# A one carried in each sorted row, so that two biases become rows of their weights

### Which function is being tuned?

```python
def ffn(x, gate_W, gate_b, W1, b1, g1, be1, W2, b2, g2, be2):
    xf = x.reshape(BN, D)                                 # D = 256
    scores = xf @ gate_W + gate_b                         # 4 experts
    top, idx = top_k(scores, 2); weights = softmax(top)
    def expert(...):
        h = relu(layernorm(xf @ w1 + bb1) * gg1 + bbe1)
        return layernorm(h @ w2 + bb2) * gg2 + bbe2
    return xf + sum(weights * expert_out[idx])

x = x + 0.5 * ffn(layernorm(x), ...)
x = x + attention(layernorm(x), Wq, Wkv, Wo)
x = x + 0.5 * ffn(layernorm(x), ...)
```

### Which lines change?

Each row now carries a one in its first place, then its 256 values, then the four facts. The matmuls still read the first 256 places: the one and 255 values. Since the values sum to zero, the last is minus the sum of the others, so the last row of the gate's weights and of W1 is subtracted from the other 255, and the bias takes the row that meets the one. The bias matmuls of gate and first product go.

```diff
-    ROW, CW, CS, CM, CI = 264, D, D + 2, D + 3, D + 4
+    ROW, CX, CW, CS, CM, CI = 264, 1, D + 1, D + 3, D + 4, D + 5
...
-        bias = sb("bias", [BROWS, 4, D], bf16)
+        bias = sb("bias", [BROWS, 2, D], bf16)
...
-            load("w1_loaded", st_w1.rearrange("p (a n) -> p a n", n=D), W1.rearrange("e (c p) n -> p (e c) n", p=P))
+            v = st_w1.rearrange("p (e c n) -> p e c n", e=NEXP, c=C)
+            load("w1_loaded", v[0:1, :, 0, :], b1.rearrange("(o e) n -> o e n", o=1))
+            load("w1_loaded", v[1:P, :, 0, :], W1[:, 0:P - 1, :].rearrange("e p n -> p e n"))
+            load("w1_loaded", v[:, :, 1, :], W1[:, P - 1:D - 1, :].rearrange("e p n -> p e n"))
+            load("w1_loaded", last_w1, W1[:, D - 1:D, :].rearrange("e o n -> o e n").broadcast_to([P, NEXP, D]))
...
+                for m in range(2, 4):
+                    step(eng.memset(rowt[m][:, :, 0:CX], 1.0))
...
-                    ins = eng.activation(dst[:, t, 0:D], src[:, t, :], ACT.Identity, bias=rneg[k][i % 2][:, t:t + 1],
+                    ins = eng.activation(dst[:, t, o:o + D], src[:, t, :], ACT.Identity, bias=rneg[k][i % 2][:, t:t + 1],
...
+                step(eng.tensor_tensor(gw[:, 1, :], gw[:, 1, :], last_gw, ALU.subtract))
+                step(eng.memset(last_gw[0:1, :], 0.0))
+                step(eng.tensor_tensor(gw[:, 0, :], gw[:, 0, :], last_gw, ALU.subtract))
...
-                    eng.wait_ge(sem["w1_loaded"], 16)
+                    eng.wait_ge(sem["w1_loaded"], 16 * NW1)
+                    v = st_w1.rearrange("p (e c n) -> p e c n", e=NEXP, c=C)
+                    step(eng.tensor_tensor(v[:, :, 1, :], v[:, :, 1, :], last_w1, ALU.subtract))
+                    step(eng.memset(last_w1[0:1, :, :], 0.0))
+                    step(eng.tensor_tensor(v[:, :, 0, :], v[:, :, 0, :], last_w1, ALU.subtract))
                     centre(0, st_w1)
...
-                        eng.matmul(v, src[:, c, t * P:(t + 1) * P], gw[:, c, :], start=(c == 0), stop=False)
-                    mm = eng.matmul(v, rows_of[:, 0, :], bias[:, 3, 0:NEXP], start=False, stop=True)
+                        mm = eng.matmul(v, src[:, c, t * P:(t + 1) * P], gw[:, c, :], start=(c == 0), stop=(c == C - 1))
...
-                            products(v, lambda a, c: xbt[a][:, (2 * c + b) * P:(2 * c + b + 1) * P],
-                                     lambda w, c: expert_of(w1[w], e, c), True)
-                            mm = eng.matmul(v, rows(e), bias[:, 0, :], start=False, stop=True)
+                            mm = products(v, lambda a, c: xbt[a][:, (2 * c + b) * P:(2 * c + b + 1) * P],
+                                          lambda w, c: expert_of(w1[w], e, c), False)
```

More of the change, by code:

```diff
@@ L295, in macaron_kernel @@
         st_qkv, st_wo = kf[1][:, 0:3 * C * D], kf[1][:, 3 * C * D:4 * C * D]
-        st_g = gw[:, :, :].rearrange("p c n -> p (c n)")
-        st_b = space[0:BROWS, 0:4 * D].rearrange("p (m n) -> p m n", m=4)
-        bpart = space[0:BROWS, 4 * D:6 * D].bitcast(bf16).rearrange("p (m n) -> p m n", m=4)
+        last_w1 = kf[1][:, 4 * C * D:4 * C * D + NEXP * D].rearrange("p (e n) -> p e n", e=NEXP)
+        last_gw = ot[:, 4 * NEXP * C + NEXP:4 * NEXP * C + 2 * NEXP]
+        st_b = space[0:BROWS, 0:2 * D].rearrange("p (m n) -> p m n", m=2)
+        bpart = space[0:BROWS, 2 * D:3 * D].bitcast(bf16).rearrange("p (m n) -> p m n", m=2)
         rowsum = ot[:, 0:2 * NEXP * C].rearrange("p (m n) -> p m n", m=2)
-        bsum = ot[0:BROWS, 2 * NEXP * C:2 * NEXP * C + 2]
+        bsum = ot[0:BROWS, 2 * NEXP * C:2 * NEXP * C + 1]
         expert_row = ot[0:BROWS, 4 * NEXP * C:4 * NEXP * C + NEXP]
@@ L417, in macaron_kernel @@
         late_rank, tail_rank = [bank[:, m, 0:(T + 1) * NPAIR] for m in (6, 7)]
-        NSMALL = 1 + 9 + 3
+        NSMALL = 4 + 6
+        NW1 = 4
         NREST = 4
-        NPOOL_FIRST = 5
-        NPOOL_A0 = NPOOL_FIRST + 23
+        NPOOL_FIRST = 7
+        NPOOL_A0 = NPOOL_FIRST + 25
         NPOOL = NPOOL_A0 + 23
         NDVE_BIAS = 1
-        NDVE_SMALL = NDVE_BIAS + 14
-        NDVE_W1 = NDVE_SMALL + 3
+        NDVE_SMALL = NDVE_BIAS + 17
+        NDVE_W1 = NDVE_SMALL + 6
         NDVE_W2 = NDVE_W1 + 3
@@ L439, in _ @@
                 load(f"x_loaded_{i}", xin[i][:, :, :], seq_rows(x, i))
-            load("small_loaded", st_g.rearrange("p (c n) -> p c n", c=C), gate_W.rearrange("(c p) n -> p c n", p=P))
+            load("small_loaded", gw[0:1, 0, :], gate_b.rearrange("(o n) -> o n", o=1))
+            load("small_loaded", gw[1:P, 0, :], gate_W[0:P - 1, :])
+            load("small_loaded", gw[:, 1, :], gate_W[P - 1:D - 1, :])
+            load("small_loaded", last_gw, gate_W[D - 1:D, :].broadcast_to([P, NEXP]))
             eng.wait_ge(sem["dve_setup"], NDVE_BIAS)
-            for m, b in enumerate((b1, b2, be1)):
+            for m, b in enumerate((b2, be1)):
                 for r in range(3):
                     load("small_loaded", st_b[r * BSTEP:r * BSTEP + NEXP, m, :], b)
-            for r in range(3):
-                load("small_loaded", st_b[r * BSTEP:r * BSTEP + 1, 3, 0:NEXP], gate_b.rearrange("(o n) -> o n", o=1))
-            load("w1_loaded", st_w1.rearrange("p (a n) -> p a n", n=D), W1.rearrange("e (c p) n -> p (e c) n", p=P))
+            v = st_w1.rearrange("p (e c n) -> p e c n", e=NEXP, c=C)
[3 more added lines that the diff above has]
+            load("w1_loaded", last_w1, W1[:, D - 1:D, :].rearrange("e o n -> o e n").broadcast_to([P, NEXP, D]))
             load("weights_loaded", st_w2.rearrange("p (a n) -> p a n", n=D), W2.rearrange("e (c p) n -> p (e c) n", p=P))
@@ L574, in _ @@
             step(eng.memset(fill[:, CI:CI + 1].bitcast(i32), FAR))
+            for m in range(2):
+                step(eng.memset(rowt[m][:, :, 0:CX], 1.0))
             assert cp[0] == NPOOL_FIRST
@@ L793, in _, with normed @@
                           fill[:, :].unsqueeze(1).broadcast_to([P, NEMPTY, ROW])).then_inc(sem["empty_stored"], 16)
-            def normed(k, i, src, dst, tiles=range(T)):
+            def normed(k, i, src, dst, tiles=range(T), o=0):
                 eng.wait_ge(sem[f"ln_neg_{k}"], at(f"ln_neg_{k}", i))
                 for t in tiles:
-                    ins = eng.activation(dst[:, t, 0:D], src[:, t, :], ACT.Identity, bias=rneg[k][i % 2][:, t:t + 1],
+                    ins = eng.activation(dst[:, t, o:o + D], src[:, t, :], ACT.Identity, bias=rneg[k][i % 2][:, t:t + 1],
                                          scale=rstd[k][i % 2][:, t:t + 1])
@@ L819, in rows_normed @@
                 eng.wait_ge(sem[f"rows_sorted_{k}{m}"], at(f"rows_sorted_{k}{m}", i // NROWT[k] - 1))
-                normed(k, i, src, rowt[m], tiles)
+                normed(k, i, src, rowt[m], tiles, CX)
             def a0_turned(i):
@@ L870, in ffn @@
                     for b in range(2):
-                        ins = eng.activation(acc[m % NACC][:, b, :], xb[m % NXB][:, b, 0:D], ACT.Identity,
+                        ins = eng.activation(acc[m % NACC][:, b, :], xb[m % NXB][:, b, CX:CX + D], ACT.Identity,
                                              bias=xb[m % NXB][:, b, CM:CM + 1], scale=xb[m % NXB][:, b, CS:CS + 1])
@@ L999, in small_setup @@
                 eng.wait_ge(sem["pool_setup"], NPOOL_FIRST)
-                step(eng.tensor_reduce(bsum[:, :], st_b[:, 0:2, :], AX.X, ALU.add))
+                step(eng.tensor_tensor(gw[:, 1, :], gw[:, 1, :], last_gw, ALU.subtract))
+                step(eng.memset(last_gw[0:1, :], 0.0))
+                step(eng.tensor_tensor(gw[:, 0, :], gw[:, 0, :], last_gw, ALU.subtract))
+                step(eng.tensor_reduce(bsum[:, :], st_b[:, 0:1, :], AX.X, ALU.add))
                 step(eng.tensor_scalar(bsum[:, :], bsum[:, :], -1.0 / D, None, ALU.mult))
-                step(eng.tensor_tensor(st_b[:, 0:2, :], st_b[:, 0:2, :],
-                                       bsum[:, :].unsqueeze(2).broadcast_to([BROWS, 2, D]), ALU.add))
+                step(eng.tensor_tensor(st_b[:, 0, :], st_b[:, 0, :], bsum[:, :].broadcast_to([BROWS, D]), ALU.add))
                 for r in range(3):
@@ L1472, in ffn @@
                                            is_transpose=True)
-                                mm = eng.matmul(v, bias[:, 2, c * P:(c + 1) * P], rows(held[m][b][j]), start=False,
+                                mm = eng.matmul(v, bias[:, 1, c * P:(c + 1) * P], rows(held[m][b][j]), start=False,
                                                 stop=True)
@@ L1485, in ffn @@
                                      lambda w, c: expert_of(w2[w], e, c), True)
-                            mm = eng.matmul(v, rows(e), bias[:, 1, :], start=False, stop=True)
+                            mm = eng.matmul(v, rows(e), bias[:, 0, :], start=False, stop=True)
                         mm.then_inc(sem["z_ready"], 1)
```

### What does the profiler show before the change?

How to read it: one execution, slowest core, us unless ns; L and a number is a source line. 1 busy time by engine, 2 the same in 40 slices (tenths; PEclk the granted TensorE clock), 3 DMA queues, 4 the chain that set the end, 5 groups by cost and what they waited for, 6 DMA issues and landing times.

```text
span 1905.4 us, 44411 instructions
## 1 busy us (share of the span) xinstructions
PE 1613.6 (85%) x13288; PEld 1216.4 (64%) x13288; DVE 1331.5 (70%) x3549; ACT 1128.1 (59%) x2795; POOL 1057.0 (55%) x1709
## 2 busy tenths in 40 slices
PE   4464999999458899999999999999998839999995
PEld 4464899999344455555555555555554438999994
DVE  6764788888527567677777677777767346888885
ACT  2341678767235666666666666666665515666663
POOL 5775577777523344444554445544453334777775
PEclk9999999999768999999999999999999859999997
DMA  6233122221077755557655566455661021222210
GB/s 203 93 118 108 42 63 63 62 62 50 30 122 112 123 95 91 108 99 127 108 98 108 100 127 107 99 108 100 115 107 42 29 99 45 64 63 65 60 54 20
DMA packets 147647, 166.11 MB, mean 87 GB/s; under 512 B 16310, under 2 KB 138204, under 8 KB 147422
## 3 DMA queue, kind: packets, MB, share of 16 engines
q1 hardware_dynamic: 133774, 128.37, 33.9%
q0 software_dynamic: 12864, 34.10, 5.7%
q10 hardware_dynamic: 784, 0.81, 0.1%
HBM read 100.75 MB, written 63.25 MB: 86 GB/s over the span
## 4 chain that ended last, share of the span: by engine, by line
PE 66%; DVE 9%; issue 7%; ACT 6%; POOL 6%; DMA 3%; SPq 1%; DVEq 0%; POOLq 0%; ACTq 0%
PE bank L1386 25%; PE bank L1546 9%; PE bank L1530 6%; PE bank L1510 5%; PE bank L1574 5%; ACT space L908 4%; PE bank L1471 3%; DVE bm L1285 3%; PE bank L1393 2%; PE bank L1378 2%; PE bank L1512 2%; POOL sorted L607 2%; PE bank L1486 2%; PE bank L1459 2%; PE bank L1473 2%
## 5 line engine op out<-in xcount | busy, mean ns | idle before, releaser
L1285 DVE TENSOR_REDUCE bm<-bank 128x4 f32<-128x512 f32 x640 | 435.1, 686 | 241.7 <-PE bank L1512 238.1
L908 ACT ACTIVATE space<-bank 128x512 f32<-128x512 f32 x640 | 370.2, 595 | 310.0 <-PE bank L1546 197.0
L745 POOL TENSOR_SCALAR_AFFINE_SELECT space<-space 128x256 f32<-128x256 f32 x512 | 200.6, 409 | 443.3 <-ACT space L908 442.6
L850 ACT ACTIVATE space<-bank 128x256 bf16<-128x256 f32 x560 | 209.8, 380 | 202.4 <-PE bank L1459 118.9
L1510 PE MATMUL bank<-ks,qsa 96*128 96x512 bf16 (+3 forms) x1024 | 279.0, 312 | 45.3 <-DVE bm L1285 27.9
L1530 PE MATMUL bank<-qsa,ks 99*128 99x512 bf16 (+3 forms) x1024 | 249.2, 305 | 55.4 <-ACT space L908 50.3
L1386 PE MATMUL bank<-w_h,xtO_l 128*128 x1120 | 247.2, 305 | 8.2 <-DVE xtO_l L1266 8.2
L1510 PEld LDWEIGHTS bank<-ks,qsa 96*128 96x128 bf16 x1024 | 101.2, 99 | 199.9 <-DVE bm L1285 121.6
L1386 PEld LDWEIGHTS bank<-w_h,xtO_l 128*128 128x128 f32 x1120 | 199.0, 196 | 10.1 <-issue 9.9
L1512 PE MATMUL bank<-mask_q,identb 128*128 128x128 bf16 x1024 | 197.0, 224 | 0.0
L1546 PE MATMUL bank<-space,va 128*17 128x512 f32 (+3 forms) x2048 | 183.2, 454 | 1.4 <-POOL space L745 1.4
(11 more groups left out here) (259 smaller groups left out, 4426.6 us busy)
## 6 DMA issues: line engine op xcount, KB each, us to landing
scratch<-chunks SPq DMA_DIRECT2D x64, 384.0 KB, 2.5
qsa<-scratch SPq DMA_DIRECT2D x192, 128.0 KB, 4.5
ks<-scratch SPq DMA_DIRECT2D x192, 128.0 KB, 7.8
qsa<-sorted SPq DMA_DIRECT2D x108, 132.0 KB, 2.1
x<-out_dram SPq DMA_DIRECT2D x16, 512.0 KB, 4.8
res<-out_dram SPq DMA_DIRECT2D x16, 512.0 KB, 10.1
chunks<-sorted SPq DMA_DIRECT2D x32, 132.0 KB, 2.1
x<-in_L_attn_x_dram SPq DMA_DIRECT2D x6, 512.0 KB, 4.2
```

The source lines that it names most:

```text
L745: ins = eng.affine_select(out=v, in_=v, compare_op=ALU.is_ge, fill=0.0, base=0, pattern=[[0, 2], [1, P]], channel_multiplier=-1)
L850: ins = eng.activation(junk[:, (4 if done == "z" else 0) + 2 * b + m, :], halves(src(b))[:, m, :], ACT.Square, accum_out=dst[:, 2 * b + m: ...
L908: eng.activation(dst, v, ACT.Exp, scale=SCALE).then_inc(sem["exp_ready"], 1)
L1285: eng.tensor_reduce(dst, src, AX.X, ALU.max).then_inc(sem["block_maxima"], 1)
```

### How long did it take before?

| what | value |
|---|---|
| time, median of 3 runs | 1906.41 us (1906.34 to 1907.4) |
| profiled execution, its own time | 1907.31 us |
| its span | 1905.4 us |
| busy over the span | PE 85%, DVE 70%, ACT 59%, POOL 55% |
| 300 to 400 us (first block) | PE 100.00, DVE 84.34, ACT 77.83, POOL 76.29 us busy |
| 1600 to 1700 us (second block) | PE 100.00, DVE 84.38, ACT 68.60, POOL 76.13 us busy |
| 0 to 185 us (gate and sort) | PE 92.75, DVE 120.39, ACT 60.81, POOL 123.77 us busy |
| L1459, bias matmul of the first product | 280 matmuls |
| L1394, bias matmul of the gate | 128 matmuls, 166 ns (first stage) |
| DVE, setting up the biases (L1000 to L1014) | 11.66 to 20.19 us |
| DVE, centring the first weights (L993 to L995, 128x2048) | 2.28, 0.17 and 2.29 us, from 41.70 us without a wait before |
| gate stage, chain that ended last | a POOL step (L583) about every 8.2 us |

### What happened to the run time?

Change in run time: +0.5%.

The change makes the kernel slightly slower: median 1917.75 us of 7 runs (1908.44 to 1919.38) against 1906.41 us (1901.29 to 1908.76). The ratio is 1.005, with a 95% interval of 1.0033 to 1.0067. The forecast was 1897 us.

What follows compares the result with a forecast made beforehand. PE is busy without a gap in the feed-forward blocks, but a loop through ACT, POOL and DVE soon binds: blocks 7 to 10 us, gate about 1, setup nothing; 1906.4 minus 9 gives 1897 us, between 1880 and 1903.

Steps and rivals of the forecast that it cites:

- The setup cancels: Setup: DVE saves some 3.5 us on biases but spends about 3.3 us more on weights, subtractions and a memset.
- The limit of the feed-forward step: Feed-forward blocks: a loop without the removed matmuls lets each step shrink only 0.10 to 0.15 us, 7 to 10 us over 70 units.
- PE's price of a bias matmul: First product on PE: each bias matmul adds about 0.12 us, four per unit 0.48 us.
- The way to the other side: Strongest slower case: the loop already binds and gives nothing, late weights delay the first sort, 1909 us; slower had chance 0.05.
- The gate's bias matmuls: Gate: they lie where POOL sets the pace, or in attention between other waits; removing them saves about 1 us.

### Why was the prediction wrong?

The main cause of the slower time is one load in the setup. To put the bias in partition 0, the change loads 127 rows of W1 into partitions 1 to 127. This transfer runs on about one of 16 DMA engines (mean share 0.07, 22 GB/s, from 12 to 28 us), and SyncE's next issue stands for 18.98 us. The input of the fourth sequence is queued behind it, VectorE idles 30.13 us, and the first feed-forward block starts at 207.4 instead of 182.4 us. Cutting that load into 112 and 15 rows brought the changed kernel from 1917.75 to 1895.42 us; putting the 127-row load alone into the old kernel cost 19.4 us.

Point by point:

- **"The setup cancels", wrong, and the step that failed.** The prediction counted VectorE's instructions: 3.5 us saved on biases, 3.3 us more on the weights. These are not far off: in the changed kernel the two subtractions and the memset take 3.65 us (62.82 to 66.47), and the bias setup takes 6.2 us (12.01 to 18.21) instead of 8.5, so 2.3 are saved. But the new loads were costed at nothing, though the diff shows the 127 rows, and in the old kernel's SyncE timeline all later input loads already stand in the same queue. The setup term was +25 us, not 0.
- **The limit of the feed-forward step, right in the main.** The prediction had PE's saving cut short by a loop through ACT, POOL and DVE with 0.2 to 0.3 us of slack over two steps, so 0.10 to 0.15 us a step instead of 0.48. Measured: 8.60 to 8.47 us in the second block, 8.68 to 8.56 in the first, and PE waits at its transposes for DVE's split, as expected (5.9 us in 19 waits in the second block from 1610 to 1860 us, none before). That the loop closes over two steps was argued and isn't shown: the steps come in threes or stand at 8.57 us, with POOL's power at 1.04 or 1.51 us. The blocks lost 5.2 and 6.9 us, 12 in all against 7 to 10 foreseen. With only these matmuls left out of the old kernel the time fell by 12.5 us, about 2.5 us more than the top of that term. Part of the rest beyond 70 steps of some 0.12 us lies in the first steps of each block, which no wait holds up yet and which fell by 0.51 us each, from 8.54 to 8.03; the remainder the runs don't tell apart from the spread of single executions.
- **PE's price of a bias matmul, right.** Estimated at 0.12 us each from the starts around it. A unit's first product, up to the transposes behind it, takes 2.92 us instead of 3.41, so the four cost 0.49 us, 0.12 each.
- **The way to the other side, half right.** It had the blocks gain nothing and the weights come late for the first sort, 1909 us. The blocks did gain. The delay does reach the start of the first block, but not by way of the weights: the fourth sequence's input arrives late, and by ten times the few microseconds allowed.
- **The gate's bias matmuls, about 1 us: not isolated.** With W1's load cut, gate change and all, the kernel took 1895.42 us, and with only the first product's bias matmuls left out of the old one 1892.91 us. But in the former the first block still starts 6.5 us later than in the old kernel, so a gain of some us could hide there; cutting the gate's 127-row load too took 3.1 us off that start, but nothing that the times can show (1894.99 us). The attention stage doesn't settle it either: 1039.7, 1048.6 and 1052.0 us in the three profiles without the gate's bias matmuls, 1048.0, 1051.4 and 1052.8 with them.

Without the load, the forecast of 1897 us would have come close: with it cut in two the kernel took 1895.42 us. That is in part luck, since the terms were not those forecast: in that kernel's profile the start still cost 6.5 us instead of nothing, the blocks gave 12.0 us instead of 7 to 10, attention was 2.8 us shorter, and the rest is the spread of single executions. The range was too narrow at the top because the setup had a price for each engine's arithmetic and none for its queue.

### What carries over to other kernels?

A change that shifts data by one partition also reshapes the transfers that bring it. Look at the partition count of every new load, cut a count such as 127 (112 and 15 mended it here), and see what stands behind the load in the same queue: a slow transfer delayed a load that had nothing to do with it. And when an engine seems saturated, look for the first wait with little slack before multiplying its saving: PE gave up 0.49 us a step and the step gave 0.12 to 0.13.

### What did the runs show of the hardware?

- A load of 127 partitions (508 rows of 1 KB) kept one DMA engine's worth of traffic, 22 to 23 GB/s, in two different kernels. As loads of 112 and 15 partitions the same bytes moved in a stretch with 280 GB/s and a mean share of 0.92.
- The price shows on the *next* issue in the queue: 0.41 us for the 127-row load itself, 18.98 us for the one behind it. A load of 127 rows of 16 bytes, 2 KB in all, was issued in 0.29 us and held the next issue for 4.89 us; cut into 112 and 15 rows, three issues took 1.30 us. The input loads were still in flight there (mean share 1.01 from 3 to 10 us), so the two figures give no rule by rows or bytes.
- The same POOL power of 128x4 values took 1.04 us in some steps of the second block and 1.51 us in others. It lies in the loop that paces the changed kernel's step; the runs don't say what makes it slow.
